# Centring and block sizes on ScalarE, the residual bias on GpSimd, and the stages behind the first norm one step later

### What does this kernel compute?

```python
def fp4_quant_dequant(x):                       # blocks of 16
    scale = jnp.maximum(jnp.max(jnp.abs(xb), axis=-1, keepdims=True) / 6.0, 1e-12)
    xn = xb / scale
    idx = jnp.searchsorted(_MID, jnp.abs(xn))
    return (_GRID[idx] * jnp.sign(xn) * scale).reshape(shape)
...
x = _layernorm(x + attention(x))                # (8, 2048, 256)
gate = fp4_linear(x, w_gate)                    # 256 -> 704
y = fp4_linear(x, w_up)
h = silu(gate) * y
x = _layernorm(x + fp4_linear(h, w_down))
```

### What does the change do?

The norms' centring (z - mean) moves to ScalarE, and is kept without the factor rstd, with the sign turned (nx1, c2); rstd enters later, in the scale of the blocks (xscale) and in nz2. The rounding constant is taken from the absolute value on ScalarE and one maximum on VectorE, in place of a bit mask and a product with maximum. The two variances share one addition and one rstd operation. yb goes to GpSimd. All stages behind the first norm come one step later, with more buffers (LAG 5 to 7), and the order of work on GpSimd and VectorE is rewritten.

```diff
-LAG = 5
+LAG = 7
+SPREAD = 2.0 ** 22
...
@@ GpSimd, one step @@
+                if has(4):
+                    quant_div(h_quant, it, t - 4, hv, h, hinv[:, :], INNER // BLOCK, h_scale, 4, 4)
+                if has(2):
+                    quant_div(x_quant, it, t - 2, xv[:, :], nx1[:, (t - 2) % 6, :], xinv[:, :], H // BLOCK,
+                              x_scale, 4, 3)
+                if has(0):
+                    residual(it, t)
                 if has(-1):
                     shift_product(it, t + 1)
+                if has(4):
+                    wait(pool, h_magic, after_tile(it, t - 4, more=1))
+                    pool.tensor_tensor(hv, hv, hp.bitcast(F32), ALU.add).then_inc(h_quant, 1)
...
+                    pool.tensor_tensor(hp.bitcast(F32), hv, hp.bitcast(F32), ALU.subtract).then_inc(h_quant, 1)
+                    h_times_scale(it, t - 4)
+                if has(2):
+                    wait(pool, x_magic, after_tile(it, t - 2, more=1))
+                    pool.tensor_tensor(xv[:, :], xv[:, :], xp[:, :].bitcast(F32), ALU.add).then_inc(x_quant, 1)
...
+                    pool.tensor_tensor(xp[:, :].bitcast(F32), xv[:, :], xp[:, :].bitcast(F32),
+                                       ALU.subtract).then_inc(x_quant, 1)
...
+                    pool.tensor_tensor(blocks(xq[:, t % 2, :]), blocks(xp[:, :].bitcast(F32)),
+                                       spread(xscale[:, t % 2, :], H // BLOCK), ALU.mult).then_inc(x_quant, 1)
+                if has(1) or has(6):
+                    wait(pool, var_set, t)
+                    pool.tensor_tensor(rstd[:, t % 8, :], ve[:, :], minus_half[:, :], ALU.pow).then_inc(rstd_set, 1)
...
@@ ScalarE, one step @@
                 copy_p(0)
                 copy_p(1)
+                if has(4):
+                    size_of(h_quant, t - 4, hp.bitcast(F32), hv, h_abs)
...
                     act.activation(probs[:, t % 2, 0:(i + 1) * P], psS[:, 0:(i + 1) * P], ACT.Exp,
                                   bias=exp_bias[:, t % 2:t % 2 + 1],
                                   accum_out=row_sum[:, t % 2:t % 2 + 1]).then_inc(exp_done, 1)
...
+                if has(3):
...
+                    act.activation(xT_hi[:, :], x_bank[:, 0:H], ACT.Copy).then_inc(xT_hi_set, 1)
                 if has(2):
+                    size_of(x_quant, t - 2, xp[:, :].bitcast(F32), xv[:, :], x_abs)
...
+                if has(6):
...
+                    act.activation(c2[:, t % 2, :], nz2[:, :], ACT.Identity, scale=-1.0, bias=mv2[:, 0:1]).then_inc(c2_set, 1)
+                if has(7):
+                    wait(act, rstd_set, t - 1)
...
+                    act.activation(x2[:, (t - 7) % 2, :], c2[:, (t - 7) % 2, :], ACT.Identity,
+                                   scale=rstd2(t - 7)).then_inc(x2_done, 1)
...
+                if has(1):
+                    wait(act, ln1, after_tile(it, t - 1, 4, 4))
+                    act.activation(nx1[:, (t - 1) % 6, :], z1[:, :], ACT.Identity, scale=-1.0,
+                                   bias=mv1[:, 0:1]).then_inc(nx1_set, 1)
+                if has(3):
                     silu(0)
                     silu(1)
...
@@ VectorE, one step @@
+                def magics(done, size, tile, magic):
+                    wait(dve, size, after_tile(it, tile, more=1))
+                    dve.tensor_scalar(magic, magic.bitcast(F32), 1.5 * SPREAD, None, ALU.max).then_inc(done, 1)
+                if has(4):
+                    gated(t - 4, 1)
+                    h_max(t - 4, 1)
...
+                    dve.tensor_scalar(hscale[:, t % 2, :], hamax[:, :], SIXTH * NUDGE, 1e-12 * NUDGE,
+                                      ALU.mult, ALU.max).then_inc(h_scale, 1)
+                if has(6):
...
+                    dve.scalar_tensor_tensor(out=nz2[:, :], in0=nx1[:, (t - 6) % 6, :], scalar=rstd1(t - 6),
+                                             in1=psO[:, 0:H], op0=ALU.mult, op1=ALU.subtract).then_inc(ln2, 1)
+                if has(4):
...
+                    dve.reciprocal(hinv[:, :], hscale[:, t % 2, :]).then_inc(h_scale, 1)
                 rest_of_p(0)
                 rest_of_p(1)
...
-                    dve.tensor_tensor(yb[:, t % 2, :], y_in[:, t % (2 * CHUNK), :], vbias[:, :], ALU.add).then_inc(yb_set, 1)
...
-                    dve.tensor_scalar(x2[:, (t - 5) % 2, :], z2[:, :], mv2[:, 0:1], rstd2[:, :],
-                                      ALU.subtract, ALU.mult).then_inc(x2_done, 1)
...
-                    dve.tensor_scalar(x1[:, (t - 1) % 4, :], z1[:, :], mv1[:, 0:1], rstd1[:, :],
-                                      ALU.subtract, ALU.mult).then_inc(x1_done, 1)
-                if has(2):
-                    gated(t - 2, 0)
...
+                    dve.tensor_scalar(ve[:, :], moments[:, :, 1], EPS, None, ALU.add).then_inc(var_set, 1)
+                if has(3):
+                    gated(t - 3, 0)
                 if has(1):
...
+                    block_max(x_scale, nx1[:, (t - 1) % 6, :], xamax[:, :])
+                if has(3):
+                    h_max(t - 3, 0)
                 if has(1):
...
+                    dve.tensor_scalar(xsize[:, :], xamax[:, :], SIXTH * NUDGE, 1e-12 * NUDGE,
+                                      ALU.mult, ALU.max).then_inc(x_scale, 1)
...
+                    dve.reciprocal(xinv[:, :], xsize[:, :]).then_inc(x_scale, 1)
+                    wait(dve, rstd_set, t)
...
+                    dve.tensor_scalar(xscale[:, (t - 1) % 2, :], xsize[:, :], rstd1(t - 1), -1.0 / NUDGE,
+                                      ALU.mult, ALU.mult).then_inc(x_scale, 1)
```

More of the change, by code:

```diff
@@ L120, in program @@
         row_sum, row_inv = sb("row_sum", [P, 2]), sb("row_inv", [P, 1])
[L121 to L124, removed]
+        st1, st2 = sb("st1", [P, 6]), sb("st2", [P, 6])
+        moments = sb("moments", [P, 2, 2])
+        mv1, mv2 = moments[:, 0, :], moments[:, 1, :]
+        ve, rstd = sb("ve", [P, 2]), sb("rstd", [P, 8, 2])
+        xamax, xsize, xinv = (sb(n, [P, H // BLOCK]) for n in ("xamax", "xsize", "xinv"))
+        hamax, hinv = (sb(n, [P, INNER // BLOCK]) for n in ("hamax", "hinv"))
         xscale, hscale = sb("xscale", [P, 2, H // BLOCK]), sb("hscale", [P, 2, INNER // BLOCK])
@@ L278, in wait, with rstd1, rstd2 @@
                 eng.wait_ge(semaphore, value)
+        def rstd1(tile):
+            return rstd[:, (tile + 1) % 8, 0:1]
+        def rstd2(tile):
+            return rstd[:, (tile + 6) % 8, 1:2]
         def exists(tile, end):
@@ L436, in has @@
                     return exists(t - lag, end)
+                if has(4):
[5 more added lines that the diff above has]
+                    residual(it, t)
+                if has(-1):
+                    shift_product(it, t + 1)
@@ L447, in step @@
[L447 to L471, removed]
@@ L803, in step @@
                                       negate=True).then_inc(max_merged, 1)
-                if has(5):
-                    wait(dve, ln2, after_tile(it, t - 5, 4, 1))
-                    dve.bn_stats(st2[:, :], z2[:, :]).then_inc(ln2, 1)
+                if has(6):
+                    wait(dve, ln2, after_tile(it, t - 6, 3, 1))
+                    dve.bn_stats(st2[:, :], nz2[:, :]).then_inc(ln2, 1)
                 if has(0):
@@ new lines, in step @@
+                if not (has(0) and groups(i) > 1):
+                    h_magics()
+                if len(work) > 1:
+                    rest_of_work(it, *work[0])
+                if has(6):
+                    wait(dve, ln2, after_tile(it, t - 6, 3, 2))
+                    dve.bn_aggr(mv2, st2[:, :]).then_inc(ln2, 1)
+                rest_of_p(2)
+                if len(work) > 1:
+                    rest_of_work(it, *work[1])
+                rest_of_p(3)
+                rest_of_v()
+                rest_of_x()
@@ L874, in step @@
+                if has(2):
+                    magics(x_magic, x_abs, t - 2, xp[:, :])
                 for item in work[0:1] if len(work) == 1 else work[2:3]:
                     rest_of_work(it, *item)
-                if late and has(3):
-                    exponents(h_exponent, h_quant, t - 3, hv, hp)
                 if has(1):
@@ L883, in step @@
                     wait(dve, pv_group, after_group(it, t, 0))
-                    wait(dve, ln1, after_tile(it, t - 1, 5, 1))
+                    wait(dve, yb_set, after_tile(it, t - 1, more=1))
+                    wait(dve, nx1_set, after_tile(it, t - 2, more=1))
+                    wait(dve, ln1, after_tile(it, t - 1, 4, 1))
                     dve.scalar_tensor_tensor(out=z1[:, :], in0=psO[:, 0:H], scalar=row_inv[:, :],
                                              in1=yb[:, (t - 1) % 2, :], op0=ALU.mult, op1=ALU.add).then_inc(ln1, 1)
-                if late and has(3):
-                    magics(h_magic, h_exponent, t - 3, hp)
@@ L916, in step @@
-                if has(2):
-                    gated(t - 2, 0)
-                if has(1):
-                    wait(dve, x1_done, after_tile(it, t - 1, more=1))
```

(14 more changed lines are left out.)

252 lines of the change are left out of this document (95 added, 157 removed).

### Where does the old version spend its time?

The page is one execution under the profiler, slowest core; times in us unless marked ns, Lnnn a source line. Parts: engine busy times, 40 slices in busy tenths (PEclk is TensorE's granted clock), DMA queues, the critical chain, the costliest instruction groups (busy, mean ns, idle before and its releaser), DMA issues.

```text
span 2245.0 us, 40465 instructions
## 1 busy us (share of the span) xinstructions
PE 2085.6 (93%) x14292; PEld 1958.7 (87%) x14292; DVE 1862.9 (83%) x5043; ACT 1103.8 (49%) x2114; POOL 1415.0 (63%) x1429
## 2 busy tenths in 40 slices
PE   3799998999989999899988999899998999989997
PEld 3689997999888998799988999789998899978997
DVE  7887789887898778987799877988779887898776
ACT  1445454544555545555554554455454554554542
POOL 4476557765577656765567655676556765577556
PEclk7899999999999999999999999999999999999998
DMA  2000000000000000000000000000000000000000
GB/s 76 10 18 18 8 20 17 20 18 8 18 20 18 20 15 11 17 20 18 18 20 8 18 19 15 19 20 9 17 18 19 18 20 8 18 17 20 8 8 15
DMA packets 39178, 39.37 MB, mean 18 GB/s; under 512 B 3521, under 2 KB 38722, under 8 KB 38978
## 3 DMA queue, kind: packets, MB, share of 16 engines
q1 hardware_dynamic: 38978, 36.78, 5.3%
HBM read 19.99 MB, written 16.78 MB: 16 GB/s over the span
## 4 chain that ended last, share of the span: by engine, by line
PE 55%; DVE 26%; POOL 11%; issue 4%; ACT 3%; DMA 0%; SPq 0%; POOLq 0%; DVEq 0%; ACTq 0%
PE psS L935 9%; PE psS L937 9%; PE psS L936 9%; PE psO L935 7%; PE psO L937 6%; PE psO L936 6%; DVE xp L759 3%; POOL hq L427 3%; DVE hamax L741 2%; DVE ffn L737 2%; DVE x L914 2%; PE psA L1070 2%; POOL ffn L462 2%; DVE chunk_max L800 2%; POOL ffn L421 2%
## 5 line engine op out<-in xcount | busy, mean ns | idle before, releaser
L564 ACT ACTIVATE probs<-psS,exp_bias 128x128 f32<-128x128 f32 (+15 forms) x128 | 149.7, 1170 | 579.8 <-DVE exp_bias L812 579.8
L935 PE MATMUL psS<-wgu_hi,xT_hi 128*128 128x352 f32 x1024 | 346.4, 338 | 25.5 <-DVE xT_lo L833 24.5
L935 PE MATMUL psO<-v_hi,pT_hi 128*128 128x256 f32 x1088 | 332.1, 305 | 16.8 <-DVE pT_lo L723 16.7
L936 PE MATMUL psS<-wgu_lo,xT_hi 128*128 128x352 f32 x1024 | 333.2, 325 | 0.0
L937 PE MATMUL psS<-wgu_hi,xT_lo 128*128 128x352 f32 x1024 | 332.9, 325 | 0.0
L937 PE MATMUL psO<-v_hi,pT_lo 128*128 128x256 f32 x1088 | 311.3, 286 | 0.0
L936 PE MATMUL psO<-v_lo,pT_hi 128*128 128x256 f32 x1088 | 310.5, 285 | 0.0
L458 POOL TENSOR_TENSOR rstd<-ve,minus_half 128x1 f32<-128x1 f32 x128 | 94.6, 739 | 268.9 <-DVE ve L848 268.9
L421 POOL TENSOR_TENSOR xv<-x,xinv 128x256 f32<-128x256 f32 x128 | 79.7, 622 | 278.5 <-DVE xinv L754 278.5
L935 PE MATMUL psS<-yT_hi,qT_hi 128*128 128x512 f32 (+3 forms) x640 | 242.8, 379 | 1.6 <-DVE wd_lo L709 1.5
L935 PEld LDWEIGHTS psO<-v_hi,pT_hi 128*128 128x128 f32 x1088 | 210.1, 193 | 28.0 <-DVE pT_lo L723 24.8
(11 more groups left out here) (155 smaller groups left out, 6416.3 us busy)
## 6 DMA issues: line engine op xcount, KB each, us to landing
y_in<-in_L_attn_y_all SPq DMA_DIRECT2D x32, 512.0 KB, 3.9
out<-x SPq DMA_DIRECT2D x128, 128.0 KB, 1.7
raw_d<-in_L_ffn_w_down SPq DMA_DIRECT2D x1, 704.0 KB, 7.4
ffn<-in_L_ffn_w_gate SPq DMA_DIRECT2D x1, 640.0 KB, 5.1
ffn<-in_L_ffn_w_up SPq DMA_DIRECT2D x1, 640.0 KB, 6.2
probs<-in_L_attn_Wq SPq DMA_DIRECT2D x1, 256.0 KB
probs<-in_L_attn_Wk SPq DMA_DIRECT2D x1, 256.0 KB
probs<-in_L_attn_Wv SPq DMA_DIRECT2D x1, 256.0 KB
```

The lines of the kernel that those rows point to most:

```text
L564: act.activation(probs[:, t % 2, 0:(i + 1) * P], psS[:, 0:(i + 1) * P], ACT.Exp, bias=exp_bias[:, t % 2:t % 2 + 1], accum_out=row_sum[:, t ...
L935: pe.matmul(dst, a_hi, b_hi, start=first, stop=False)
L936: pe.matmul(dst, a_hi, b_lo, start=False, stop=False)
```

### What were the times without the change?

| what | value |
|---|---|
| time, median of 3 runs | 2248.44 us (2247.0 to 2250.52) |
| the profiled execution's own time; its span | 2246.83 us; 2245.0 us |
| TensorE, VectorE, GpSimd, ScalarE busy | 2085.6, 1862.9, 1415.0, 1103.8 us |
| one sequence of 16 steps, in the middle of the run | 270.5 us |
| VectorE: x2 (L909), exponents of x (L759), yb (L820) | 535, 673, 669 ns each, 128 times |
| VectorE: hdiv (L750), second ve (L848) | 179, 145 ns each, 128 times |
| VectorE: xscale, gated product, its maximum, hscale, z2, hinv | 164, 487, 514, 178, 419, 418 ns each |
| GpSimd: second and first rstd (L458, L477), xv product (L421), y_shift (L413) | 739, 573, 622, 789 ns each |

### Did it help?

Change in run time: +0.55%.

The changed kernel takes 2260.49 us (median of 4 runs, 2259.64 to 2262.76), the kernel before 2248.35 us (2247.0 to 2250.52): a ratio of 1.0055, 95% interval 1.0037 to 1.0072. It is slower by 12 us, where 46 us less were forecast. The profiled execution took 2259.78 us, its span is 2257.6 us.

The account below looks back on a forecast made before the run. It took VectorE to bound the short steps, then a ring through GpSimd, and TensorE the late ones. 2248 - 50 + 6 was taken as 2202 us, 8 in 10 between 2158 and 2236.

Parts of the forecast that it names:

- VectorE held the short steps: Four short steps per sequence: VectorE busy 14.1 to 15.3 of every 15.5 us; the change takes about 3.7 us a step away.
- TensorE sets the late steps: Late in each sequence: TensorE is full and nothing in the change makes its products fewer.
- a ring over GpSimd and VectorE: Short steps: GpSimd's rstd, VectorE's xscale to hinv, next h division; sets about 14.1 us instead of 15.5.
- The eight sequences were to bring 50 us: Steady part: 5.6 us a sequence in the short steps and 0.6 us in the next step, 50 us in all.
- The strongest way to the other side: ScalarE: h's absolute value delays the softmax 0.7 us in each of 128 steps, about 2290 us; slower given 0.12.
- The two extra steps at the end for 6 us net: End of the run: the two extra steps cost an estimated 6 us net.

Follow-up runs that it names:

- two further repairs of 8 us each: Against the kernel with h's rounding constant moved behind the bias (2190 us): yb back on VectorE, 2182.63 us; separately, hinv ahead of nz2 on VectorE, 2182.13 us.

### Why the prediction failed

The main cause, in one sentence: the change put one instruction, the maximum that makes the rounding constant of h, between the maxima of the score chunks (up to 512 columns each) on VectorE and so ahead of the bias of the softmax's exponential, and with that instruction moved behind the bias the kernel takes 2190.03 us instead of 2260.49, a ratio of 0.9742 to the kernel before. The 12 us by which it is slower show at the end of the run, which grew by 15.9 us, while the first sequence got 6.0 us shorter and the steady part brought nothing that could pay for the rest.

- That VectorE held the short steps (those of the early tiles, in which TensorE is not full) and would be relieved: this fits. VectorE's work in the sequence fell from 227 to 192 us, 2.2 us a step and 3.3 in those of tiles 1 to 4, where 3.7 were forecast, and with the constant moved behind the bias a sequence takes 262.2 us against 270.4. What the relief is worth by itself is not shown: with the centring and the last product back on VectorE that kernel took 2336 us, with the sizes of h and x (the basis of the rounding constants) back there 2340 us, each about 150 us more, for operations that take some 1.1 and 0.8 us a step where nothing holds them. But in both runs some of them stood ahead of the splits that TensorE waits for and took up to 1.9 us each beside GpSimd's work, so load, order and this holding are mixed in the 150 us.
- That TensorE sets the late steps, so that nothing is won there: right. The steps of tiles 13 to 15 take 19.3 to 20.2 us in the kernel before, in the changed one and with the constant moved.
- That a ring over GpSimd and VectorE (11 us of GpSimd's work, 0.6 of gaps, and 2.4 from GpSimd's rstd over VectorE's xscale, gated product and hinv to the next division of h) would then set the short steps at about 14.1 us: the ring was incomplete. This is the step that failed. In the steps of tiles 1 and 2, which lead to a softmax of one chunk, the size was right: 13.85 us, of which 11.55 from GpSimd's division to the end of rstd and 2.29 to the next division. But rstd ended there only 0.1 us before VectorE came to xscale, which did not stand idle for it, so that the rows do not show this ring to be the only one. Where the scores fill two chunks or more, a longer ring holds: division of h on GpSimd, absolute value on ScalarE, constant on VectorE, remaining maxima, bias, exponential, v and xT, first norm, its centring and the gate's silu on ScalarE, gated product, hinv, division. There steps take 15.7 to 15.8 us (tiles 3 to 7) and 17.3 us (tiles 8 and 9, before 15.5 and 16.6). The centring ahead of the silu is a second new link of this ring, and no run moved it alone. The eight sequences were to bring 50 us; outside the filling of the pipeline at the start they brought none (1.8 us more). I had added up the engines' loads and one ring, and not followed the new waits along the program order of each engine.
- The strongest way to the other side, that the absolute value of h stands before the exponential and makes it wait for GpSimd's division: this came nearest to what happened, as the exponential did wait for that division. In the softmax of tiles 1 to 3, with one chunk, it did so through ScalarE's order as feared (0.5 to 1.0 us behind its bias); from tile 4 on it waited through VectorE's order, and there lay the 70 us. With the absolute value moved behind the exponential as well as the constant behind the bias, the kernel got 73 us slower than with the constant alone moved (2262.74 us), as the copies that TensorE needs then stood behind it.
- The two extra steps at the end for 6 us net: the end (from the last exponential on) cost 15.9 us and the filling of the pipeline gave back 6.0, so 9.9 net. The lag by itself, tried on the kernel before with no operation moved, lengthened the end by 6.7 us and shortened the first sequence by 5.5 (2251.2 us, ratio 1.0015). Another 2.8 us came from ScalarE's order, in which the copies of hT stood behind c2 and x2. Taking x ahead of h there won 1.2 us at most, in two tries. The remaining 5 us or so of the end are not settled: TensorE's work behind the last exponential takes 52.95 us there and 50.52 with the lag alone, at a granted clock of 0.81 and 0.82 in the last stretch (0.79 in that of the kernel before, so the clock was no lower than there). That extra hand-offs make up the rest is a guess; no run took it apart.

TensorE's granted clock in the end of the changed kernel, by windows (length, busy PE, PEld, DVE, ACT, POOL, clock):

```profile
2183.70:2205.00 21.30, 20.31 (x161) 19.71 (x160) 11.88 (x34) 12.57 (x24) 10.51 (x10) 1.00 0.02 8
2205.00:2230.00 25.00, 18.30 (x115) 17.84 (x115) 15.36 (x38) 8.81 (x20) 16.05 (x17) 0.89 0.05 15
2230.00:2257.60 27.60, 14.34 (x86) 13.50 (x84) 10.88 (x25) 6.45 (x14) 11.53 (x10) 0.81 0.06 21
```

In the last stretch TensorE works 14.34 of 27.60 us, and 0.81 of the clock is granted on average: part of it runs at 1.2 GHz instead of 2.4.

With that instruction moved the kernel took 2190 us, near the 2202 that were forecast (the sum as written, 2248 - 50 + 6, gives 2204). That nearness is partly luck, as two terms were off in opposite directions: a sequence got 8.2 us shorter and not 6.2, and the end still cost 15.8 us.

### What carries over to other kernels?

Where several engines run their programs in order and hand tiles round, follow each new wait along the program order of its engine: whatever stands behind it waits too, and one instruction in front of a softmax cost 70 us, more than the change was forecast to win. Count the rings and their lengths, not only the busiest engine. A repair that brings less than its ring promises does not show that another ring stands just behind: two further repairs of 8 us each brought less than half of their forecasts, and together they still won 16.7 us. Price a longer pipeline at both ends: one step more lengthened the end by 6.7 us and shortened the start by 5.5 us.

### What did the runs show of the hardware?

A TENSOR_SCALAR of VectorE on a 128x256 tile, from SBUF to SBUF, is held in these traces by an operation of GpSimd that is under way when it starts. In the changed kernel 77 of the 128 constants of x started beside such an operation, and each ended 0.15 to 0.16 us behind it; the other 51 took 0.28 us. The mask of x takes 281 ns at its shortest and 1.74 us beside GpSimd's addition of 1.69 us; x2 with the same shape took 1785 ns on average where it stood beside that addition or the subtraction behind it, and 405 ns (median) in the kernel before. Not every operation with its input in SBUF is held: the first norm's statistics (BATCH_NORM_STATS2 of a 128x256 tile) keep 428 ns on average in the changed kernel, and none took over 430, though 93 of 128 started beside GpSimd. Operations that read PSUM keep their time too: the chunk maxima average 599 to 608 ns in all these kernels. The Trainium skill, "SBUF — State Buffer", section "Who interferes with whom", says that VectorE in a two-port mode and GpSimd share a pair of ports and that "Whoever issues first gets the shared pair for the whole instruction"; this case's trace agrees, in the rows with 1.74 and 1.69 us, though no row shows which mode an operation ran in.

On ScalarE the same work has an even price in the changed kernel: nx1, c2 and x2 take 509, 517 and 513 ns on average, each of them between 492 and 528, and the absolute value of h 793 ns. The Trainium skill, "ScalarE: Activation LUTs", section "Table sets: the hidden batching unit", says that cheap functions such as identity and abs are in every set of tables; the trace agrees, with 250 table loads in the changed kernel against 252 before, all of them for the silu and the exponential and one at the start.
